# Last stage of a four-layer kernel: another order of PSUM banks for gate and up, and an earlier signal for silu

**Profiler page.** The page is one execution under the profiler, slowest core; times in us unless marked ns, Lnnn a source line. Parts: engine busy times, 40 slices in busy tenths (PEclk is TensorE's granted clock), DMA queues, the critical chain, the costliest instruction groups (busy, mean ns, idle before and its releaser), DMA issues. The chain is left out here.

```text
span 978.9 us, 19448 instructions
## 1 busy us (share of the span) xinstructions
PE 893.6 (91%) x6022; PEld 825.6 (84%) x6022; DVE 770.8 (79%) x1610; ACT 544.7 (56%) x1861; POOL 430.3 (44%) x339
## 2 busy tenths in 40 slices
PE   7899999999999968776789999999977899999997
PEld 5789999999999957665689999999965788888896
DVE  3678787777777748989777778778756899999996
ACT  2588788788788812233145555555533555455442
POOL 3343444342333347565353343434433545555543
PEclk9999999999999979896799999999958999999999
DMA  9400100100000050001000000000000000000000
GB/s 294 122 1 1 27 2 1 26 2 1 1 2 1 2 163 1 0 0 12 5 2 0 0 0 0 0 0 0 1 0 1 7 21 16 21 16 20 18 22 33
DMA packets 30131, 20.64 MB, mean 21 GB/s; under 512 B 15052, under 2 KB 28796, under 8 KB 30076
## 3 DMA queue, kind: packets, MB, share of 16 engines
q1 hardware_dynamic: 30076, 19.96, 6.9%
HBM read 15.37 MB, written 4.19 MB: 20 GB/s over the span
## 5 line engine op out<-in xcount | busy, mean ns | idle before, releaser
L598 ACT ACTIVATE sx<-sx,mn 128x77 f32<-128x77 f32 x512 | 176.4, 353 | 14.6 <-DVE mn L715 14.6
L409 POOL TENSOR_TENSOR sx<-sx,rs 128x1232 f32<-128x1232 f32 x32 | 72.0, 2251 | 114.8 <-DVE rs L722 114.8
L598 ACT ACTIVATION_READ_ACCUMULATOR sx<-sx,mn 128x1 f32 x512 | 99.3, 194 | 0.0
L1412 POOL TENSOR_TENSOR q_out<-q_grid,q_scale 128x960 f32<-128x960 f32 (+2 forms) x37 | 59.5, 1608 | 84.5 <-DVE q_grid L1399 84.5
L126 PE MATMUL d_ps_g<-wgu_high,xqT_high 128*128 128x512 f32 (+1 forms) x192 | 76.7, 399 | 9.3 <-DVE xqT_low L1790 9.3
L1613 ACT ACTIVATE c_sx<-c_sx,factor 128x1232 f32<-128x1232 f32 x32 | 42.4, 1326 | 76.2 <-POOL c_sx L1464 76.2
L1464 POOL TENSOR_TENSOR c_sx<-c_sx,c_mn 128x1232 f32<-128x1232 f32 x32 | 72.0, 2250 | 25.4 <-DVE c_mn L1689 25.4
L525 PE MATMUL a_ps_y<-VO_high,pT_high 128*128 128x256 f32 x320 | 81.5, 294 | 0.4 <-ACT pT_high L588 0.4
L1365 POOL TENSOR_TENSOR q_v<-q_in,q_inv 128x960 f32<-128x960 f32 (+2 forms) x37 | 59.4, 1606 | 43.8 <-DVE q_inv L1358 43.8
L1542 PEld LDWEIGHTS c_ps_o<-VB,c_pT 128*128 128x128 f32 (+1 forms) x640 | 76.2, 196 | 1.6 <-issue 1.1
L1542 PE MATMUL c_ps_o<-VB,c_pT 128*128 (+4 forms) x640 | 76.5, 277 | 1.0 <-DVE c_onT_low L1671 1.0
(11 more groups left out here) (228 smaller groups left out, 2758.4 us busy)
## 6 DMA issues: line engine op xcount, KB each, us to landing
X<-in_x SPq DMA_DIRECT2D x4, 1024.0 KB, 9.2
out<-X SPq DMA_DIRECT2D x32, 128.0 KB, 1.7
wnat<-in_ffn_gu SPq DMA_DIRECT2D x1, 1408.0 KB, 7.8
mask<-in_mask_a SPq DMA_DIRECT2D x4, 308.0 KB, 5.3
mask<-in_mask_c SPq DMA_DIRECT2D x4, 308.0 KB, 6.2
X<-in_L_WkT SPq DMA_DIRECT2D x2, 512.0 KB, 5.6
X<-in_L_WvT SPq DMA_DIRECT2D x2, 512.0 KB, 9.6
Wq<-in_L_Wq SPq DMA_DIRECT2D x1, 1024.0 KB, 9.1
```

Of the source, the lines that this page charges most:

```text
L409: nc.gpsimd.tensor_tensor(by_head(sx[:, t % 2, :]), by_head(sx[:, t % 2, :]), rs[:].unsqueeze(2).to_broadcast([P, H, NK]), ALU.mult).then_ ...
L598: op = nc.scalar.activation(s, s, ACT.Exp, bias=mn[:, k:k + 1], scale=-1.0, accum_out=sm[:, k:k + 1])
L1412: nc.gpsimd.tensor_tensor(blocks(span(i, qout[u][:, HALF:])), blocks(span(i, grid[:])), spread(span(i, scale[u][:])), ALU.mult).then_inc(q ...
```

**Starting point.**

| | before |
|---|---|
| median of 3 runs | 980.05 us (978.69 to 985.27) |
| profiled execution: its own time / span in the profile | 980.6 / 978.9 us |
| busy: PE / DVE / ACT / POOL | 893.6 / 770.8 / 544.7 / 430.3 us |
| stretch 720 to 760 us (the last stage fills): PE / DVE busy | 28.26 / 25.66 us of 40 |
| stretch 840 to 880 us (the steady part): PE / DVE busy | 39.51 / 37.95 us of 40 |

**Task.**

```python
def fp4_linear(x, w):
    return einsum('bsk,nk->bsn', fp4_quant_dequant(x), fp4_quant_dequant(w))   # blocks of 16
gate = fp4_linear(x, w_gate)          # x: layernormed, 256 wide; gate and up: 704 wide
y = fp4_linear(x, w_up)
h = silu(gate) * y
return fp4_linear(h, w_down)          # back to 256
```

**Change tried.** Gate and up are computed bank by bank in the order second, first, third instead of first, second, third. A new semaphore is raised after the first bank, when both banks that hold gate are complete, and silu waits for it instead of for all three banks. The product on VectorE gets an added wait for all three banks.

```diff
-        twice_done, near_done = sem("d_twice_done"), sem("q_near_done")
+        twice_done, near_done, gate_done = sem("d_twice_done"), sem("q_near_done"), sem("d_gate_done")
...
                     def product(t, u):
+                        dve.wait_ge(gu_done, t + 1)
                         dve.wait_ge(silu_done, t + 1)
...
-                        for a in range(0, 2 * F, BANK):
+                        for a in (BANK, 0, 2 * BANK):
                             z = min(a + BANK, 2 * F)
                             for c in range(DC):
                                 mm = split_product(nc, ps_g[:, a:z], [x[:, c, :] for x in xqT],
                                                    [w[:, c, a:z] for w in wgu], c == 0, c == DC - 1)
+                            if a == 0:
+                                mm.then_inc(gate_done, 1)
                         mm.then_inc(gu_done, 1)
...
                     def gate_up(t):
-                        act.wait_ge(gu_done, t + 1)
+                        act.wait_ge(gate_done, t + 1)
                         if later(t):
                             act.wait_ge(h_done, t)
                         nc.scalar.activation(sg[:], gate, ACT.Silu).then_inc(silu_done, 1)
```

**Effect.** Change in run time: -0.36%.

The changed kernel takes 977.29 us (median of 11 runs, 975.32 to 978.14) beside 980.21 us for the kernel before in the same session (median of 11). The medians differ by 2.9 us. The ratio estimated from the runs is 0.9964, 95% interval 0.9948 to 0.9980 (the quotient of the two medians, 0.9970, lies inside it): a small but clear gain. The profiled execution took 978.07 us with a span of 976.4 us.

The account below looks back on a forecast made before the run. The prediction took VectorE's own queue to set the steady pace, with silu on the path only in the fill. Savings of 3.0 and 0.5 us, less 0.7 us, gave 980.05 - 2.8 = 977.2 us, range 974.5 to 981.0.

Parts of the forecast that it names:

- Early silu counts only in the fill: Last stage: steady tiles gain nothing, VectorE's queue being busy and silu already 1.0 us early; savings come where the pipeline fills.
- The bank order by itself costs and gives nothing: Gate and up on the matrix engine: same work in another order, no product removed; no time counted.
- About 1.0 us for each of the first three tiles: Fill of the last stage: silu skips waiting for six matmuls, so the first three products save about 3.0 us together.
- Half a microsecond for the fourth tile: Fill, fourth product: 0.5 us saved, since its 1.16 us wait was shorter and the quantization's chain begins to bind.
- 0.7 us back for the added wait: VectorE's busy queue: the product's added wait for the third bank costs 0.7 us, an estimate without its own row.
- Nothing at the drain: Drain: little waiting for silu is left, then VectorE waits for the down product, not held by silu; nothing counted.

**Why the prediction came out, and which of its steps did not.**

The time was forecast at 977.2 us and measured at 977.29 us, beside 980.21 us for the kernel before. The cause is the fill of the last stage, its first tiles, before the pipeline is full. There TensorE, ScalarE and VectorE wait for each other in a ring, and the early silu shortens the ring; the shorter idle time then keeps TensorE's clock up in the fourth tile. With the change in the first three tiles alone, the kernel took 976.33 us beside 979.61 us, and the stage (from its first gate matmul to its last residual) became 3.58 us shorter, more than the 2.79 us of the whole change.

**Early silu counts only in the fill: right.** The forecast said that in the steady tiles VectorE's own queue sets the time of the product, silu being 1.0 us early already. The change from the seventh tile on made nothing faster: 981.23 us beside 979.61 us.

**The bank order by itself costs and gives nothing: right.** With it alone the time was 979.94 us beside 979.61 us.

**About 1.0 us for each of the first three tiles: too large.** The forecast took the six matmuls that silu no longer waits for. But the product still waits for the last of them, so what falls away is silu's time (0.76 us) and a step between engines behind the third bank. The waits shrank by 0.8 to 0.9 us (2.12 to 1.25, 2.04 to 1.26, 2.13 to 1.32 us). From the stage's first gate matmul, the third product came 18.93 us later before and 16.48 us later after: 2.45 us for three tiles, not 3.0. Of these, 0.08 us lie in the first tile's gate and up (5.43 us instead of 5.51 us), which ran in part at the lower clock in both kernels.

**Half a microsecond for the fourth tile, because its wait for silu was shorter and the quantization begins to bind: too small, and not for silu's sake.** That tile waited for silu because its gate and up ran in part at TensorE's lower clock: granted 0.71 in the stretch, 5.50 us instead of 3.95 us, after the third idle gap of 1.9 us. With gaps of 1.1 us the clock stayed at 1.00, and the distance to the third product fell from 7.77 to 6.52 us: 1.25 us, not 0.5. The product then followed the reciprocals at once: VectorE's queue of quantization steps, with a wait of 0.96 us for GpSimd in it, set its start. So the quantization did bind, as forecast, but only when the whole wait for silu was gone. Two runs settle it. With early silu left out from the fourth tile on, the distance stayed at 6.52 us. With no early silu at all, but eight matmuls of no use in each gap, the clock stayed at 1.00 and the distance was 6.52 us too. The Trainium skill, "TensorE: Matmul & The Clock Gate", Part 1: The HAM clock gate, says that the clock's level is set by how busy the array has been recently; the run with the matmuls of no use agrees, with 1.00 in the stretch instead of 0.71. Why the clock fell after the third gap of 1.9 us and not after the first or second, no run shows.

**0.7 us back for the added wait: right, and nearly in size.** Measured from the stage's first gate matmul, the changed kernel was 3.70 us ahead at the fourth product (26.70 against 23.00 us) and 2.84 us ahead at the loop's last product (181.75 against 178.91 us): 0.86 us lost between. Of this, 0.12 us is not the wait's. It fell between the fourth and the fifth product (6.64 us instead of 6.52 us), where one quantization step of VectorE took 0.73 us instead of 0.61 us; with the change in the first three tiles alone, and so without the added wait there, the distance is 6.65 us too. That kernel also reaches the fourth product after 23.00 us, and its stage is 0.79 us shorter than that of the changed kernel (237.54 against 238.33 us): this is what the change costs from the fourth tile on. The added wait alone, with silu as before, lengthened the stage by 1.05 us, 0.16 us of it in the first four tiles. The loss shows ahead of every second product, 0.06 to 0.07 us in the steady part (0.25 us after the operation ahead of it instead of 0.19 us); 18 steady tiles took 128.35 us instead of 127.58 us (778.80 to 907.15 after, 782.16 to 909.74 before), of which the nine delays make about 0.6 us. The Trainium skill, "Perfetto Trace Analysis", Identifying Dependency Chains, says that an instruction waiting on several engines may have extra semaphore instructions put ahead of it. The profiles agree as far as they go: the changed kernel counts ten instructions more (19458 against 19448) and has ten delayed products, in every second tile from the seventh to the twenty-fifth, while the kernel with the change in the first three tiles alone counts 19448 and has none of them. No row shows such an instruction itself.

**Nothing at the drain: right.** The last product came without waiting for silu, but the residual behind it then waited 0.96 us for the down product instead of 0.34 us.

The sum in the stage is 2.45 + 1.25 - 0.12 - 0.79 = 2.79 us. The forecast had 3.0 + 0.5 - 0.7 = 2.8 us. Two terms were wrong in opposite directions, 0.55 us too much and 0.75 us too little, so the total hides them: that it came within 0.1 us of the measured time is luck.

**What to carry to other kernels.**

When a signal is sent earlier, look for every wait that it does not shorten: the gain is the part of the chain behind the last such wait, here silu's 0.8 us and not the 1.0 us of matmuls. Read the fill and the drain tile by tile, since a pipelined loop may hide exactly what its fill exposes, and limit the early signal to the tiles where it is on the path: a wait added to the queue that sets the pace is paid in every round. In a row where a wait is shorter than its neighbours, check the granted clock before explaining it.

**What the runs showed of the hardware that was not expected.**

Three idle gaps of 1.9 us between bursts of gate and up left TensorE at full clock for the second and third tile and at half clock (matmuls of 512 columns every 0.43 us instead of every 0.23 us) for most of the wide matmuls of the fourth; with gaps of 1.1 us, or with matmuls of no use that left 0.9 us of each gap idle, this did not happen. A wait that was always met before the next one still delayed the product by 0.06 to 0.07 us in one of the two copies of the step in the loop's body, and not in the other.
